# Stores of finished rows issued from ScalarE's queue, and the second half's results read into memory of their own

**Trace summary.** How to read it: one execution, slowest core, us unless ns; L and a number is a source line. 1 busy time by engine, 2 the same in 40 slices (tenths; PEclk the granted TensorE clock), 3 DMA queues, 4 the chain that set the end, 5 groups by cost and what they waited for, 6 DMA issues and landing times. The chain is left out here.

```text
span 2446.8 us, 64993 instructions
## 1 busy us (share of the span) xinstructions
PE 2206.8 (90%) x26460; PEld 1982.2 (81%) x26460; DVE 1971.5 (81%) x3210; ACT 1059.2 (43%) x2204; POOL 451.9 (18%) x421
## 2 busy tenths in 40 slices
PE   6999999999999999999999999999999976599782
PEld 3556678888888888889888888888888975599782
DVE  8776568999999999999989999999988867644455
ACT  4754414444444444444444444444434435455441
POOL 7261010000000000000000000000000006377331
PEclk9999999999999999999999999999999985599896
DMA  6112220111111111101111111111111313254555
GB/s 163 10 39 90 107 65 5 48 49 49 49 49 49 49 49 48 41 24 38 46 49 49 48 49 49 49 49 49 49 45 50 67 42 109 82 170 152 180 164 204
DMA packets 122111, 169.31 MB, mean 69 GB/s; under 512 B 10350, under 2 KB 97924, under 8 KB 121820
## 3 DMA queue, kind: packets, MB, share of 16 engines
q1 hardware_dynamic: 106044, 129.10, 18.6%
q0 software_dynamic: 15776, 36.02, 5.1%
HBM read 62.17 MB, written 102.90 MB: 67 GB/s over the span
## 5 line engine op out<-in xcount | busy, mean ns | idle before, releaser
L1038 PE MATMUL bank<-feat,a_high 128*128 128x256 f32 x4900 | 839.6, 294 | 1.2 <-DVE a_low L869 1.0
L1038 PEld LDWEIGHTS bank<-feat,a_high 128*128 128x128 f32 x4900 | 671.7, 192 | 1.9 <-issue 1.8
L869 DVE TENSOR_TENSOR a_low<-bank,a_high 128x512 fp32r<-128x512 f32 x625 | 423.1, 677 | 132.4 <-ACT a_high L966 132.1
L1038 PE MATMUL bank<-feat,a_low 128*128 128x256 f32 x2450 | 493.4, 283 | 0.2 <-issue 0.2
L966 ACT CAST a_high<-bank 128x512 fp32r<-128x512 f32 x625 | 365.4, 589 | 266.4 <-PE bank L1025 191.3
L878 DVE TENSOR_TENSOR acc<-acc,bank 128x512 f32<-128x512 f32 x625 | 418.5, 670 | 23.8 <-PE bank L1038 5.3
L1013 PE MATMUL bank<-hot_hi,hot_lo 64*64 64x98 f32 x12800 | 364.2, 251 | 47.0 <-DVE hot_hi L860 41.9
L1038 PEld LDWEIGHTS bank<-feat,a_low 128*128 128x128 f32 x2450 | 379.4, 191 | 0.1
L860 DVE TENSOR_TENSOR hot_hi<-hot_a,hot_b 128x1664 f32<-128x1664 bf16 x200 | 377.0, 1885 | 0.0
L1013 PEld LDWEIGHTS bank<-hot_hi,hot_lo 64*64 64x64 f32 x12800 | 287.5, 133 | 103.7 <-issue 56.4
L958 ACT COPY a_more<-bank 128x392 f32<-128x392 f32 x416 | 181.8, 489 | 349.8 <-PE bank L1013 349.8
(11 more groups left out here) (256 smaller groups left out, 2543.3 us busy)
## 6 DMA issues: line engine op xcount, KB each, us to landing
dispatched<-blank SPq DMA_DIRECT2D x26, 2080.0 KB, 12.5
rows<-dispatched SPq DMA_DIRECT2D x114, 130.0 KB
feat<-feat_rows SPq DMA_DIRECT2D x25, 512.0 KB, 4.2
feat_rows<-feat_out SPq DMA_DIRECT2D x24, 512.0 KB, 2.8
later_rows<-results SPq DMA_DIRECT2D x18, 640.0 KB, 5.9
out<-acc SPq DMA_DIRECT2D x9, 640.0 KB
acc<-in_x SPq DMA_DIRECT2D x2, 2048.0 KB, 19.0
later_rows<-in_w SPq DMA_DIRECT2D x16, 256.0 KB, 4.1
```

The lines of the kernel that those rows point to most:

```text
L869: nc.vector.tensor_tensor(a_low[:, slot, :, 0:w, :].rearrange("p u t (e l) -> p (t e) u l", e=2), ab[slot][:, 0:w * 2 * P].rearrange("p (h ...
L1038: last = nc.tensor.matmul(ob[slot][:, t * D:(t + 1) * D], a[:, slot, u, t, :], feat[:, s, u, h, :], start=m == 0, stop=m == len(products) - 1)
```

**Starting point.**

| | before |
| --- | --- |
| median of 3 runs | 2446.27 us (2442.58 to 2450.07) |
| profiled execution, its own time | 2448.53 us |
| its span in the profile | 2446.8 us |
| TensorE busy | 2206.8 us (90%) |
| VectorE busy | 1971.5 us (81%) |
| ScalarE busy | 1059.2 us (43%) |
| GpSimd busy | 451.9 us (18%) |
| queue of SyncE (hardware_dynamic) | 129.10 MB, 18.6% of 16 engines' span |

**Task.**

```python
def _moe(tokens, router_w, w1, b1, w2, b2):
    ...
    rw, re = jax.lax.top_k(probs, TOP_K)            # TOP_K = 2, of 8 experts
    ...
    out = tokens
    for e in range(E):
        h = jax.nn.gelu(tokens @ w1[e] + b1[e], approximate=False)
        y = h @ w2[e] + b2[e]
        out = out + combine[:, e:e + 1] * y
    return out
...
x = x + _L0_ffn_ref(_layernorm(x, axis=-1)[None], ...)[0]
```

**Patch.** The stores leave SyncE's program. ScalarE issues them: those of the first four parts inside the loop over turns, each behind the weighting of a turn's output, and the others behind the loop. The second half's results are loaded into a new tensor `tail`, which has room for all 24 tiles and lies over the memory of the expert weights; these five loads have a semaphore each and no longer wait for earlier joins. The loads of the first half keep the buffer of two places and its waits.

```diff
--- before.py
+++ after.py
@@ -1253,6 +1253,8 @@
 
 def expert_phase(nc, sb, sem, *, acc, w12, wr, b12, ident, eps, bank, out, dispatched, results, blanked):
 
+    with ExitStack() as ending:
+        tail = ending.enter_context(nc.sbuf_tensor("tail", [P, 2, HALVES[1][1] - HALVES[1][0], D], F32))
     w_high = sb("w_high", [P, 2, EXPERTS, KD, D], F32R)
     w_low = sb("w_low", [P, 2, EXPERTS, KD, D], F32R)
     high, low = (w[:, :, :, :, :].rearrange("p l e k n -> p (l e) (k n)") for w in (w_high, w_low))
@@ -1316,6 +1318,10 @@
     WEIGHTS_AT = (range(0, 5), range(5, 10), range(10, 2 * EXPERTS), (), (), ())
     TURN_PAIRS = [-(-(b - a) // 2) for _, a, b in CHUNK_ENDS]
 
+    def join_parts(hf):
+        a, b = HALVES[hf]
+        return [(t, min(t + JOIN, b)) for t in range(a, b, JOIN)]
+
     w_in = [sem(f"e_expert_weights_loaded{i}") for i in range(RAW_SLOTS)]
     rounded = sem("e_expert_weights_rounded")
     w_split = sem("e_expert_weights_split")
@@ -1354,6 +1360,7 @@
     evicted = sem("f_output_weighted")
     landed = [sem(f"f_output_scattered{i}") for i in range(OUT_SLOTS)]
     join_in = [sem(f"g_results_loaded{i}") for i in range(2)]
+    tail_in = [sem(f"g_last_results_loaded{i}") for i in range(len(join_parts(1)))]
     half_sum = sem("g_results_summed")
     joined_up = sem("g_rows_joined")
     stored = sem("g_stored")
@@ -1369,10 +1376,6 @@
     def meta_of(a, b, n):
         of, less = (first_rows, 0) if a < HALVES[0][1] else (later_rows, HALVES[1][0])
         return of[:, a - less:b - less, D + n]
-
-    def join_parts(hf):
-        a, b = HALVES[hf]
-        return [(t, min(t + JOIN, b)) for t in range(a, b, JOIN)]
 
     JOINS = [(hf, a, b) for hf in range(2) for a, b in join_parts(hf)]
     FIRST_JOINS = len(join_parts(0))
@@ -1419,19 +1422,14 @@
                     for slot in range(OUT_SLOTS):
                         sp.wait_ge(landed[slot], scatters(slot, sum(TURNS_OF[:hf + 1])))
                     sp.wait_ge(sent[1], 32 * (HALVES[1][1] - HALVES[1][0]))
-                if j >= 2:
+                if hf == 0 and j >= 2:
                     sp.wait_ge(joined_up, JOINS[j - 2][2])
                 for k in range(2):
-                    sp.dma_start(joined[:, j % 2, k, 0:b - a, :], results[k * NPAD:(k + 1) * NPAD, :].rearrange(
-                        "(p t) d -> p t d", p=P)[:, a:b, :]).then_inc(join_in[j % 2], 16)
-
-            def store(j):
-                hf, a, b = JOINS[j]
-                sp.wait_ge(joined_up, b)
-                full = min(b, FULL)
-                sp.dma_start(out[a * P:full * P, :].rearrange("(t p) d -> p t d", p=P), acc[:, a:full, :]).then_inc(stored, 16)
-                if b > FULL:
-                    sp.dma_start(out[FULL * P:N, :], acc[0:LAST, FULL, :]).then_inc(stored, 16)
+                    of = results[k * NPAD:(k + 1) * NPAD, :].rearrange("(p t) d -> p t d", p=P)[:, a:b, :]
+                    if hf == 0:
+                        sp.dma_start(joined[:, j % 2, k, 0:b - a, :], of).then_inc(join_in[j % 2], 16)
+                    else:
+                        sp.dma_start(tail[:, k, a - HALVES[1][0]:b - HALVES[1][0], :], of).then_inc(tail_in[j - FIRST_JOINS], 16)
 
             for n in range(TOTAL):
                 load_rows(n)
@@ -1440,16 +1438,8 @@
                     j = i // JOIN
                     if j < FIRST_JOINS:
                         load_results(j)
-                if half_of(n) and i >= JOIN + 4 and (i - 4) % JOIN == 0 and i // JOIN - 1 < FIRST_JOINS:
-                    store(i // JOIN - 1)
-            for j in range(FIRST_JOINS):
-                if JOIN_AT + (j + 1) * JOIN + 4 >= TURNS_OF[1]:
-                    store(j)
             for j in range(FIRST_JOINS, len(JOINS)):
                 load_results(j)
-                if j > FIRST_JOINS:
-                    store(j - 1)
-            store(len(JOINS) - 1)
             sp.wait_ge(stored, 16 * (len(JOINS) + 1))
 
         @block.gpsimd
@@ -1652,8 +1642,12 @@
             def join(t):
                 j = [n for n, (_, a, b) in enumerate(JOINS) if a <= t < b][0]
                 hf, a, b = JOINS[j]
-                dve.wait_ge(join_in[j % 2], 32 * (j // 2 + 1))
-                one, two = (joined[:, j % 2, k, t - a, :] for k in range(2))
+                if hf == 0:
+                    dve.wait_ge(join_in[j % 2], 32 * (j // 2 + 1))
+                    one, two = (joined[:, j % 2, k, t - a, :] for k in range(2))
+                else:
+                    dve.wait_ge(tail_in[j - FIRST_JOINS], 32)
+                    one, two = (tail[:, k, t - HALVES[1][0], :] for k in range(2))
                 nc.vector.scalar_tensor_tensor(out=one, in0=one, scalar=row_scale[:, 1, t:t + 1], in1=two, op0=ALU.add, op1=ALU.add
                                                ).then_inc(half_sum, 1)
                 dve.wait_ge(half_sum, t + 1)
@@ -1896,6 +1890,15 @@
                 for n in WEIGHTS_AT[c]:
                     weights(n)
             exponentials(CHUNKS_OF - 1)
+            def store(j):
+                hf, a, b = JOINS[j]
+                act.wait_ge(joined_up, b)
+                full = min(b, FULL)
+                nc.scalar.dma_start(out[a * P:full * P, :].rearrange("(t p) d -> p t d", p=P), acc[:, a:full, :]).then_inc(stored, 16)
+                if b > FULL:
+                    nc.scalar.dma_start(out[FULL * P:N, :], acc[0:LAST, FULL, :]).then_inc(stored, 16)
+
+            stores = 0
             y_high_part(0)
             y_high_part(1)
             gelu(0)
@@ -1910,6 +1913,12 @@
                 if n + 1 < TOTAL:
                     h_high_part(n + 1)
                 evict(n)
+                j = stores
+                if j < FIRST_JOINS and n - TURNS_OF[0] - JOIN_AT - 1 >= JOINS[j][2]:
+                    store(j)
+                    stores += 1
+            for j in range(stores, len(JOINS)):
+                store(j)
 
 
 def kernel(**inputs):
```

**Outcome.** Change in run time: -0.72%.

| | before | after |
| --- | --- | --- |
| median of 3 runs | 2446.27 us (2442.58 to 2450.07) | 2428.39 us (2427.54 to 2430.18) |
| ratio after to before | | 0.9928 (95% interval 0.9902 to 0.9954) |
| profiled execution, its own time | 2448.53 us | 2430.18 us |
| its span | 2446.8 us | 2428.4 us |

The change makes the kernel 0.7% faster. The two spans are 18.4 us apart, and three marks that both traces have say where: the first slots that TensorE turns (slots are the memory that holds a turn's rows, and turning them is four transposes), the second slots turned after results part 1 was asked for (22 turns remain from there), and the last turned slots. The expert phase has 57 turns, 29 and 28 for the two halves, by its 114 loads of rows, and not 56.

What follows compares the result with a forecast made beforehand. The prediction took the second half's turns and the tail to be bound by hand-overs of SyncE's single queue. It summed 10 us in the turns and 5 us in the tail to 15 us, giving 2431 us, from 2423 to 2439.

Steps and rivals of the forecast that it cites:

- The queue stops at a store until the rows are joined, and that makes TensorE late three times: Second half's turns: SyncE's store waits for VectorE's joins; slots due near 2317.9 turned at 2324.11, 6.2 us late, three times.
- The load of the next results waits for the same joins, so a stop stays, but one turn later: SyncE's queue: the load of results part 2 still waits, its buffer being reused, but can leave at 2311.1 rather than 2314.45.
- The 9.7 us from asking for the results to the turned slots stay: Second half's turns: the time from 2314.45 to 2324.11 was assumed unchanged, so the slots are turned near 2320.8.
- 3.3 us each, 10 us in three: Second half's turns: each of three stops, for results parts 2, 3 and 4, gets 3.3 us shorter, 10 us in all.
- ScalarE reaches its stores after the joins and hardly waits: Loop over turns: ScalarE reaches its stores one turn after the joins, so it should hardly wait.
- The path on which the change would have lost: ScalarE waits for joins inside the turns: four stores, a turn each, cost 16.8 us, kernel 2458 us; chance of slower 0.03.
- In the tail 5 us of waits go, and no more: Tail: of VectorE's 15.7 us idle, 5.1 us wait for loads held by buffers or behind stores; 5 us counted as gain.

**Why the prediction was right.**

The forecast was 2431 us from 2423 to 2439, faster; measured were 2428.39 us. It stood on two terms, 10 us in the second half's turns and 5 us in the tail, 15 us in all; 17.9 us were measured. The turns are judged here by the last 22 of them, from the second slots (the memory of a turn's rows) that TensorE turned after results part 1 was asked for to the last turned slots, and the tail runs from there to the end.

The main cause of the measured gain is the place of a wait. Before the change SyncE, which issues loads and stores in program order, stopped at each store until VectorE had joined five tiles, and the rows for the next turns stood behind that stop. With the stores on ScalarE and nothing but the bare waits put back into SyncE's program, the 22 turns took 114.1 us, as slow as before (109.7 and 114.8); with the stores left on SyncE but issued behind the load that waits for the same joins and one more turn's rows, they took 94.3 us, faster than the change itself (100.7 and 98.8). Whole kernels say the same: with all stores on SyncE and the tail's own memory, the stores at their old places in the turns gave 2449.32 us and at the later ones 2428.35 us. So the stretch got shorter because the next rows no longer stand behind the wait, and ScalarE's queue as such brought nothing.

Point by point, each step in short:

- "The queue stops at a store until the rows are joined, and that makes TensorE late three times": right. TensorE's waits for rows in the 22 turns went from six to three, 12.1 to 6.3 us in the first trace of each kernel.
- "The load of the next results waits for the same joins, so a stop stays, but one turn later": right. The slots behind the first stop were turned 2.9 us late; 2.9 us were expected (2320.8 against 2317.9).
- "The 9.7 us from asking for the results to the turned slots stay": right at that stop, by luck. They are no fixed time: over the change's two traces, three stops each, it was 8.3 to 9.7 us. ScalarE's store left within 0.4 us of the rows there and shared the transfer engines with them; with that store a turn later it was 7.2 to 8.6 us, and with SyncE's store behind the rows 7.4 to 7.5 us.
- "3.3 us each, 10 us in three": 9.0 us between the first traces of before and after, 16.1 us between second traces of both, so that the total came near is in part luck: in a second set of runs the change gained 23.7 us (2452.36 to 2428.66). The price came from one trace of before, and the same program took 109.7 us there and 114.8 us in another. The term also held two things in one: shorter waits (5.8 and 11.3 us) and TensorE's clock (3.2 and 4.8 us), which I had not named. In the kernels with the wait in its old place TensorE was busy 96.4 to 98.7 us in the 22 turns, with a mean granted clock of 0.94 to 0.97; in those without it 92.9 to 94.4 us at 0.98 to 1.00, for the same matmuls. So the 10 us, read from how late the slots were turned, came out near only as the sum of the two.
- "ScalarE reaches its stores after the joins and hardly waits": right. The load that waits for the same joins left at 2307.16 and ScalarE's store at 2309.98; at the other two stops the store also left 2.8 us after the load. The path on which the change would have lost was not there.
- "In the tail 5 us of waits go, and no more": right, 5.5 and 6.6 us. With the second half's results read at once and all stores still on SyncE, behind those loads, the tail took 51.9 us; with the stores moved and the old buffer it took 57.7 us. So the memory of their own for the results is the whole of it. Once the first results are in, VectorE's joins now run without a stop (22.1 us), and the transfer engines are busy for 0.65 of the tail.

The rest of the measured difference, 3.9 us of 18.4 between the first two spans, lies ahead of the instructions that the change edits and was in no term of the forecast. The time to the first turned slots differs by up to 11.3 us over nine traces, and the kernels' times don't bear out that the change shortens it.

**What to carry to other kernels.**

An engine that issues transfers in program order is a queue with waits in it: read what stands behind each wait, and put a store that waits for late work behind the loads that others need next, before looking for a second queue. If a second queue is used, place its transfer where the first queue's urgent one is not in flight; here the 22 turns took 95.4 us with it so placed and 97.8, 98.8 and 100.7 us without, too little to tell in the kernel's time. A short stop of TensorE costs more than its idle time where the granted clock falls after it, so compare its busy time over the same matmuls, not only its waits.

**What the runs showed of the hardware that was not expected.**

A transfer of ScalarE's queue that leaves beside one of SyncE's queue puts it off. In the three traces with ScalarE's store at that place (the change twice, and the stores moved alone) it left within 0.4 us of the rows at all nine stops, and the slots were turned 8.3 to 9.7 us after the results were asked for, 8.9 us in the mean. With ScalarE's store a turn later it was 7.2 to 8.6 us, 7.8 in the mean of three stops, and with SyncE's store behind the rows 7.4 to 7.5 us. In the second trace of the change the store left at 2312.27 and the rows at 2312.29, and the window behind them shows the transfer engines full (the last three figures of such a line are TensorE's granted clock, the transfer engines' busy share and GB/s):

```profile
2312.00:2316.00 4.00, 4.00 (x36) 4.00 (x36) 2.69 (x9) 2.40 (x5) 2.03 (x2) 1.00 1.00 386
```

They are as full without the store: with it a turn later, the 4 us behind the rows and ahead of the store (2307.28 to 2311.28) show 404 GB/s. So the store does not fill the engines; it adds its 640 KB to what they already carry, 1.7 us at 386 GB/s as an estimate, where the slots came 1.1 to 1.4 us later in the mean. The Trainium skill states on its page "DMA: Bandwidth & Descriptors", section "Issuing engines are not separate DMA queues", that transfers of the scalar, sync and gpsimd engines run on the same 16 transfer engines and interleave. The runs agree. The same section says that a second issuing engine only saves the time to initiate the transfer, "which is usually small relative to the DMA itself". Here ScalarE's queue indeed brought nothing (98.8 and 100.7 us for the 22 turns, against 94.3 with the stores on SyncE behind the rows), but a wait in front of a transfer holds up the issuing engine too, and with the wait ahead of the rows the turns took 109.7 to 114.8 us.

After a stop of nearly the same length TensorE's clock fell in one kernel and not in the other. Windows behind the first stop, the kernel before, second trace (idle 2.90 us ahead of the slots turned at 2314.87):

```profile
2314.80:2318.00 3.20, 3.13 (x15) 3.13 (x16) 0.69 (x1) 0.59 (x1) 0.66 (x1) 0.50 0.95 313
```

and the change, second trace (idle 2.75 us ahead of the slots turned at 2319.16):

```profile
2319.10:2323.30 4.20, 4.14 (x36) 4.14 (x36) 1.36 (x3) 1.66 (x3) 0.80 (x1) 1.00 0.66 203
```

In the first the granted clock is 0.50, the 1.2 GHz level, and the four transposes that turn the slots took 1.12 us; in the second it is 1.00, 2.4 GHz, and they took 0.66 us. Why one fell and the other did not, these runs don't show.
